# A fused ViT block in fp32: attention scores two tiles to a PSUM bank in lockstep, and TensorE's identity adds moved to GpSimd

**Profile.** One profiled execution on the slowest core, in us unless ns is written; L12 is line 12 of the kernel. 1 busy time (PEld: TensorE's weight loads), 2 busy tenths in 40 slices (PEclk: granted clock), 3 DMA queues, 4 the chain that ended last, 5 costly groups with the idle time before them and its releaser, 6 DMA issues. The chain is left out here.

```text
span 2427.3 us, 64502 instructions
## 1 busy us (share of the span) xinstructions
PE 2061.4 (85%) x13675; PEld 1602.1 (66%) x13675; DVE 2124.1 (88%) x10733; ACT 1608.7 (66%) x5484; POOL 965.2 (40%) x1731
## 2 busy tenths in 40 slices
PE   3577889889888888888888888888888888888898
PEld 2455776667767666766766676676667766766677
DVE  1799999998989999898989989899998989999920
ACT  1355777776767767676767767677776767776642
POOL 2122444443434444343444434344443434444431
PEclk8577898888979888897979989898998989988755
DMA  7643233433422334331344333223443422340000
GB/s 120 72 54 44 35 46 51 57 57 48 57 33 43 52 57 57 48 57 29 46 53 57 53 52 50 40 43 52 57 57 48 57 42 42 46 54 12 5 4 7
DMA packets 153188, 114.97 MB, mean 47 GB/s; under 512 B 13690, under 2 KB 148456, under 8 KB 152776
## 3 DMA queue, kind: packets, MB, share of 16 engines
q1 hardware_dynamic: 152776, 110.50, 33.7%
HBM read 90.98 MB, written 6.49 MB: 40 GB/s over the span
## 5 line engine op out<-in xcount | busy, mean ns | idle before, releaser
L644 DVE MATCH_REPLACE8 left<-top,left 128x198 f32<-128x198 f32 x2400 | 819.4, 345 | 5.6 <-issue 5.6
L581 POOL TENSOR_TENSOR prob<-left,ex 128x198 f32<-128x198 f32 x800 | 485.3, 609 | 843.6 <-DVE left L644 460.1
L631 DVE MAX8 top<-left 128x8 f32<-128x198 f32 x2400 | 771.1, 347 | 0.9 <-issue 0.5
L790 ACT ACTIVATE ex<-pS,nmax 128x198 f32<-128x198 f32 x800 | 341.6, 427 | 210.1 <-DVE left L644 162.6
L631 DVE MAX8 top<-pS 128x8 f32<-128x198 f32 x800 | 286.2, 358 | 159.3 <-issue 149.4
L1014 PE MATMUL pS<-KT,QM 128*128 128x198 f32 x1024 | 294.4, 372 | 119.7 <-ACT ex L790 119.4
L798 ACT ACTIVATE extop<-top,nmax 128x26 f32<-128x26 f32 x800 | 251.4, 314 | 190.3 <-DVE top L631 185.8
L1255 PE MATMUL pT<-ident,prob 128*99 128x128 f32 x1600 | 371.2, 318 | 0.6 <-ACT PT L812 0.6
L1255 PEld LDWEIGHTS pT<-ident,prob 128*99 128x99 f32 x1600 | 253.5, 191 | 99.2 <-issue 81.2
L572 POOL TENSOR_SCALAR hotS<-tok_iota,slotv 96x198 f32<-96x198 f32 x256 | 264.7, 1035 | 88.5 <-ACT slotv L862 84.5
L1067 PE MATMUL pA<-tokWT,X 126*99 126x128 f32 (+1 forms) x1280 | 288.0, 358 | 7.0 <-ACT xn2T L961 3.7
(11 more groups left out here) (160 smaller groups left out, 3333.0 us busy)
## 6 DMA issues: line engine op xcount, KB each, us to landing
X<-in_x_dram SPq DMA_DIRECT2D x192, 150.1 KB
X<-in_x_dram SPq DMA_DIRECT2D x192, 149.3 KB
X<-in_x_dram SPq DMA_DIRECT2D x192, 148.5 KB
QM<-QT SPq DMA_DIRECT2D x256, 24.8 KB, 1.9
HR<-Hs SPq DMA_DIRECT2D x32, 198.0 KB
out_dram<-Y SPq DMA_DIRECT2D x32, 198.0 KB
PT<-in_L_tok_W_dram SPq DMA_DIRECT2D x1, 294.0 KB, 2.7
PT<-in_L_ffn_b_dram SPq DMA_DIRECT2D x6, 8.0 KB
```

The costliest lines, as they stand in the source:

```text
L581: pool.tensor_tensor(prob[:, q.buf, :], left[:, q.buf, :], ex[:, q.buf, :], ALU.mult) \
L631: dve.max(top[:, q.buf, 8 * r:8 * r + 8], src).then_inc(top_found[r], 1)
L644: dve.match_replace(left[:, q.buf, :], what, src, TAKEN).then_inc(taken[r], 1)
L790: act.activation(ex[:, q.buf, :], pS[q.par][:, 0:L], ACT.Exp, bias=nmax[:, q.buf:q.buf + 1]) \
```

**Old kernel.**

| | before |
|---|---|
| time, median of 3 runs | 2428.51 us (2413.65 to 2433.69) |
| time of the profiled execution | 2429.03 us |
| span of the profiled execution | 2427.3 us |
| VectorE (DVE) busy | 2124.1 us, 88% |
| TensorE (PE) busy, matmuls | 2061.4 us, 85% |
| ScalarE (ACT) busy | 1608.7 us, 66% |
| GpSimd (POOL) busy | 965.2 us, 40% |
| idle time of VectorE ahead of the first scan of a tile, put down to "issue" | 149.4 us |
| mean granted TensorE clock | 0.849 |

**Reference program.**

```python
out = jnp.concatenate([cls, tokens], axis=1) + pos          # h: (64, 198, 128), cls_tok ahead of it
...
attn = jnp.einsum('bhle,bhse->bhls', Q, K) / scale           # 8 heads of 16
k = min(int(FACTOR * math.log(L)), L)                        # 26
topv, top_idx = jax.lax.top_k(attn, k)
sm = jax.nn.softmax(topv, axis=-1)
attn_w = jnp.zeros_like(attn).at[bi, hi, li, top_idx].set(sm)
out = jnp.einsum('bhls,bhse->bhle', attn_w, V)
...
affinity = jax.nn.softmax(logits, axis=-1).transpose(0, 2, 1)
gating, index = jax.lax.top_k(affinity, k)                   # 24 tokens for each expert
...
h = h + attention(layernorm(h))
h = h + experts(layernorm(h))
```

**Change tried.** Scores are made by pairs: the tiles `t` and `t + 1` share a bank, in its two halves, and a bank is written again once the pair before last has been read. The first unit of a step has three tiles, each other unit two. VectorE takes the tiles of a unit through all four rounds in lockstep, and ScalarE takes the exponentials of a unit after the scans of its last tile, then the sums of the unit before. TensorE transposes a tile 4 slots later instead of 6. The three adds by identity matmuls become element-wise adds on GpSimd (`h_added`, `h1_added`, `y_added`). The normaliser's products with the identity move from slot 8 to slot 10, and the two 128-row ones become transposes. The second layer norm and the output projection move one or two slots back (its statistics from slot 16 to 18, the normalised `xn2` from 20 to 22, its transposed copy from 23 to 24). The code of ScalarE's other pieces moves into a function `others(s, t)`, and that of VectorE's into `after(s, t)`; apart from the slots and the semaphores named here they are as they were.

```diff
@@ -59,11 +59,12 @@
     PAIRS = T // 2 + 1
     NT = T * NG
     TAILR = 64 // H
-    EMBED = (4, 4, 3, 3, 3, 3, 2, 2)
+    EMBED = (3, 3, 3, 3, 2, 2, 2, 2)
     NB = 5
-    PE_LAG = 6
+    PE_LAG = 4
+    UNITS = [(0, 1, 2)] + [(t, t + 1) for t in range(3, T, 2)]
     HOT_SLOTS = (15, 16, 18, 20, 22, 24)
-    EV_LAG = 6
+    EV_LAG = 4
     assert L == 198 and T == 25 and T % NB == 0 and G * H * TAILR == 128
...
+                self.cols = slice(256 * self.side, 256 * self.side + L)
...
@@ -399,8 +403,8 @@
                     p = s.parity(1)
                     settle(sp, s.group(1) + 1, s.group(1) - 1)
-                    sp.wait_ge(h_copied, s.group(1) + 1)
-                    sp.wait_ge(proj_done, past(s.group(1) - 1))
+                    sp.wait_ge(h_added, s.group(1) + 1)
+                    sp.wait_ge(h1_added, past(s.group(1) - 1))
                     sp.dma_start(HR[p][:, :, :], Hs[:, :, :]).then_inc(hr_copied, 16)
                 if s.runs(-1):
                     load_x(s)
...
@@ -540,7 +544,29 @@
                         pool.wait_ge(os_copied, g + 1)
                         pool.wait_ge(proj_done, past(g))
                         pool.tensor_tensor(OT[:, :, :], OS[:, :, :], RI[:, :, :], ALU.mult).then_inc(o_made, 1)
-                    if t == 18 and s.runs(2):
+                    if t == 8 and s.runs(0):
+                        g = s.group(0)
+                        if s.known() and g == 0:
+                            pool.wait_ge(posb_ready, 1)
+                        pool.wait_ge(h_copied, g + 1)
+                        pool.tensor_tensor(Hs[:, :, :].rearrange("p (i c) d -> p i c d", i=G),
+                                           Hs[:, :, :].rearrange("p (i c) d -> p i c d", i=G),
+                                           posb[:, :, :].rearrange("p (a c) d -> p a c d", a=1)
+                                           .broadcast_to([LC, G, 2, D]), ALU.add).then_inc(h_added, 1)
+                    if t == 14 and s.runs(4):
+                        p, g = s.parity(4), s.group(4)
+                        pool.wait_ge(y_copied, g + 1)
+                        pool.wait_ge(h1_added, g + 1)
+                        pool.tensor_tensor(Y[:, :, :], Y[:, :, :], H1[p][:, :, :], ALU.add).then_inc(y_added, 1)
+                    if t == 17 and s.runs(2):
+                        p, g = s.parity(2), s.group(2)
+                        pool.wait_ge(h1_copied, g + 1)
+                        pool.wait_ge(hr_copied, 16 * (g + 1))
+                        pool.tensor_tensor(H1[p][:, :, :], H1[p][:, :, :], HR[p][:, :, :], ALU.add).then_inc(h1_added, 1)
+                    if t == 20 and s.runs(2):
                         refine(mv2, rstd2, var2_exp, newton2, s.group(2))
...
@@ -621,13 +647,13 @@
             def found(q, r):
-                settle(dve, q.n + 1, q.n - NB + 1)
+                settle(dve, q.n + 1 + q.t % 2, q.n + 1, q.n - NB + 1)
                 if r == 0:
-                    dve.wait_ge(scored, q.n + 1)
+                    dve.wait_ge(scored, q.n + 1 + q.t % 2)
                     dve.wait_ge(sum_made, past(q.n - NB + 1))
                 else:
                     dve.wait_ge(taken[r - 1], q.n + 1)
-                src = pS[q.par][:, 0:L] if r == 0 else left[:, q.buf, :]
+                src = pS[q.bank][:, q.cols] if r == 0 else left[:, q.buf, :]
                 dve.max(top[:, q.buf, 8 * r:8 * r + 8], src).then_inc(top_found[r], 1)
...
+                for ts in UNITS:
+                    tiles = [q for q in map(s.tile, ts) if q.valid]
+                    for r in range(4):
+                        for q in tiles:
+                            found(q, r)
+                        if r < len(ts) and len(ts) == 3:
+                            between(s, ts[r])
+                        elif r % 2 == 0 and len(ts) == 2:
+                            between(s, ts[r // 2])
+                        for q in tiles:
+                            take(q, r)
+                        if r in (0, 1, 3) and len(ts) == 3:
+                            after(s, ts[min(r, 2)])
+                        elif r % 2 == 1 and len(ts) == 2:
+                            after(s, ts[r // 2])
             all_steps(body, dve)
...
-                    if q.valid:
+                for u, ts in enumerate(UNITS):
+                    tiles = [q for q in map(s.tile, ts) if q.valid]
+                    before = [q for q in map(s.tile, UNITS[u - 1] if u else (-2, -1)) if q.valid]
+                    for q in tiles:
                         act.wait_ge(top_found[0], q.n + 1)
                         act.wait_ge(sum_made, past(q.n - NB + 1))
                         act.activation(nmax[:, q.buf:q.buf + 1], top[:, q.buf, 0:1], ACT.Copy, scale=-1.0) \
                            .then_inc(nmax_made, 1)
+                    for q in tiles:
                         act.wait_ge(nmax_made, q.n + 1)
-                        act.wait_ge(taken[0], q.n + 1)
+                        act.wait_ge(taken[0], tiles[-1].n + 1)
                         act.wait_ge(prob_made, past(q.n - NB + 1))
-                        act.activation(ex[:, q.buf, :], pS[q.par][:, 0:L], ACT.Exp, bias=nmax[:, q.buf:q.buf + 1]) \
+                        act.activation(ex[:, q.buf, :], pS[q.bank][:, q.cols], ACT.Exp, bias=nmax[:, q.buf:q.buf + 1]) \
                            .then_inc(exp_made, 1)
-                    if o.valid:
+                    for o in before:
                         act.wait_ge(top_found[3], o.n + 1)
                         if o.t == 0:
@@ -797,180 +1002,8 @@
                         act.wait_ge(sum_made, past(o.n))
                         act.activation(extop[:, :], top[:, o.buf, 0:KEEP], ACT.Exp, bias=nmax[:, o.buf:o.buf + 1],
...
-            def score(q, par):
-                pe.wait_ge(exp_made, past(q.n - 1))
-                if q.t == 0:
-                    pe.wait_ge(k_copied, q.group + 1)
+            def score(q):
                 qm, k = QM[q.gpar], KT[q.gpar]
-                dst = pS[q.par]
+                dst = pS[q.bank][:, q.cols]
                 if q.kind == "full":
                     pe.matmul(dst[:, 0:L], qm[:, q.img, q.head, 0:128], k[:, q.img, :], start=True, stop=True) \
                       .then_inc(scored, 1)
             def body(s):
                 for t in range(T):
                     q, m = s.tile(t), s.tile(t - PE_LAG)
-                    if q.valid:
+                    if q.valid and q.pair_starts:
+                        pe.wait_ge(exp_made, past(q.n - (1 if t == 1 else 2)))
                         if t == 0:
+                            pe.wait_ge(k_copied, q.group + 1)
                             pe.wait_ge(q_spread[q.gpar], 16 * H * (s.rounds(1) + 1))
                             pe.wait_ge(tail_made, s.group(1) + 1)
-                        score(q, s.par)
+                        score(q)
+                        if t:
+                            score(s.tile(t + 1))
...
                         for n in range(sum(EMBED[:t]), sum(EMBED[:t + 1])):
-                            r, part = divmod(n, QS + 1)
+                            r, part = divmod(n, QS)
                             i, c = divmod(r, 2)
                             dst = pA[0:LC, r * D:r * D + D]
-                            if part < QS:
-                                kp = min(SH, P - SH * part) * CP
-                                lo = XPAD + P * (LC * c - 2) + SH * part
-                                src = X[0:kp, i, lo:lo + P * (LC - 1) + 1:P]
-                                ins = pe.matmul(dst, src, tokWT[0:kp, part, :], start=part == 0, stop=False)
-                            else:
-                                ins = pe.matmul(dst, ident[0:LC, 0:LC], posb[:, c, :], start=False, stop=True)
+                            kp = min(SH, P - SH * part) * CP
+                            lo = XPAD + P * (LC * c - 2) + SH * part
+                            src = X[0:kp, i, lo:lo + P * (LC - 1) + 1:P]
+                            ins = pe.matmul(dst, src, tokWT[0:kp, part, :], start=part == 0, stop=part == QS - 1)
                         if t == len(EMBED) - 1:
                             ins.then_inc(embedded, 1)
...
-                    if t == 8 and s.runs(2):
+                    if t == 10 and s.runs(2):
                         g = s.group(2)
                         if s.runs(0):
@@ -1100,9 +1130,8 @@
                         pe.wait_ge(rwide_made, g + 1)
                         for i in range(G):
                             lo = i * (T // G)
-                            pe.matmul(pA[:, i * L:i * L + 128],
-                                      rwide[:, lo:lo + H, :].rearrange("p h e -> p (h e)"),
-                                      ident[:, :], start=True, stop=True)
+                            pe.transpose(pA[:, i * L:i * L + 128],
+                                         rwide[:, lo:lo + H, :].rearrange("p h e -> p (h e)"), ident[:, :])
...
```

(154 more changed lines are left out.)

268 lines of the change are left out of this document (170 added, 98 removed).

**After the run.** Run time went up by 2.0%.

The changed kernel takes 2470.4 us (median of 4 runs, 2466.91 to 2475.78), the kernel before 2421.59 us beside it. The ratio is 1.0203, 95% interval 1.0172 to 1.0234: the change makes the kernel slower by 2%. The profiled execution spans 2466.1 us, 38.8 us more than before.

The account below looks back on a forecast made before the run. The prediction took VectorE's top-26 scans to bound the kernel and summed 2428 - 80 won + 25 given back = 2373 us; it forecast 2375 us, range 2305 to 2440.

Parts of the forecast that it names:

- VectorE bounds the kernel, and 136 us of idle time are all that can be won: Body, 100 to 2300 us: VectorE's top-26 scans, busy 2063.77 of 2200 us, set the time; better feeding wins at most about 136.
- Lets scores run a pair of tiles ahead, so a burst may last about twice as long: Start of each two-image group: scores lead by two tiles instead of one, so TensorE bursts may double before VectorE runs dry.
- The stretch from which the burst was read: A group's start, 1125 to 1130 us: TensorE busy without a break at clock 0.50, VectorE working 2.78 of 5 us.
- 80 us won: VectorE's gaps where groups begin: 60% of the 136 us of idle time was expected to be won by better feeding.
- 25 us given back: Slots 15 to 22 and the later layer-norm slots: an allowance of 25 us for short waits, with ScalarE nearly full.
- The feared backlog of ScalarE: Slots 15 to 22: ScalarE, busy 4.81 of 5 us, must sum each tile about one tile sooner and might stall VectorE.
- The opposite case that was named: ScalarE's backlog and the later attention-to-second-norm chain stall VectorE some 4 us per group, 128 us, ending near 2475; slower: chance 0.19.
- 160 us of matmuls taken off TensorE, much of it in bursts: TensorE: removing three identity adds takes away 52.8 + 49.9 + 57.5 = 160 us, much of it in bursts where groups begin.
- GpSimd's adds at 1.3 us, hidden: GpSimd: 96 added 99x512 adds at 1.3 us each, 126 us in all, nearly all hidden as it is busy 910.89 of 2200.

**Why the prediction was wrong.**

It forecast 2375 us and a faster kernel; the time was 2470.4 us, 2% slower than before.

**The main cause: the later second norm makes TensorE late, and mostly slow, at the opening of each step.** Every step opens with a block of TensorE work (scores of tile 0, embedding, experts, a transpose), and the scores of the next tiles are issued behind it. Along with the add of `h` on GpSimd, the second layer norm moved two slots later. Its normalised rows end 5.9 us after tile 21's first scan instead of 2.5, and TensorE begins the opening's embedding 2.0 us later. On the way it waits 173.4 us in all for GpSimd's products, one of which (2.35 us per group) stands behind that norm's refinement; with the transposes put back to 6 slots behind the scores this wait went, and 82.2 us of waiting for the normalised rows themselves came in its place. VectorE's stall ahead of tiles 0 to 2 (its idle time there, the mean of 24 of the 32 groups) went from 2.02 to 5.40 us per group, 108 us in 32 groups.

The granted clock has a share in this. Before, 13 of the 24 openings ran at 2.4 GHz and VectorE stalled 0.06 us in each; in the other 11 (mean clock 0.58) it stalled 4.34 us. After, 2 ran at 2.4 GHz (2.23 us) and 22 at a mean of 0.54 (5.68 us). By an estimate from these means, 1.8 of the added 3.4 us would have come with as many fast openings as before, and 1.6 go with their loss. The later slots bring both, but what lowers the clock there no run shows.

Four runs show the parts. With nothing but those slots moved in the kernel before, the time rose by 151 us to 2574.77, and no opening was left at full clock. With the old slots and TensorE's add of `h` put back in the changed kernel, 12 were at full clock and the opening stall fell to 3.53 us, so 1.87 of the added 3.38 us go with the later chain; the kernel took 2445.48 us, still 1.0% more than before, since 1.31 us of new stalls per group came up ahead of tiles 15 and 21. The other 1.51 stay with the rest of the change. Lockstep is the likely reason, not shown: VectorE has one scan of 0.36 us to do there until the scores of both next tiles are made. But the loss does not need it: with one tile to a bank, the staggered scans and the lag of 6 slots put back, and the adds and the later slots kept, the kernel took 2488.48 us. Last, with the scores of tiles 1 and 2 issued ahead of the opening block, the changed kernel took 2390.02 us, 80 us less and 1.5% faster than before. Of that, 75 us are the smaller opening stall, at the same mean clock up to those scores (0.56 against 0.58), so they are the order.

**VectorE bounds the kernel, and 136 us of idle time are all that can be won: it holds.** Its work is 66.1 us per group before and after; the difference is stalls.

**"Lets scores run a pair of tiles ahead, so a burst may last about twice as long": this is the step that failed.** It holds inside a step, where at most 0.1 us of idle time is left ahead of any tile from 3 on. It does not hold at its head, where the burst is: the pair of tiles 1 and 2 shares its bank with the pair just before tile 0, and in TensorE's order its scores stand behind slot 0's block. The depth of the buffer says nothing about a producer that meets other work first. The stretch from which the burst was read, 1125 to 1130 us at clock 0.50, was also taken for the rule: it lies at one of the 11 slow openings, and the 13 fast ones had next to no stall to win.

On the order itself, the Trainium skill, page "PSUM — Partial Sum Buffer", section "Engine vs sequencer instructions", states that matmuls start and complete in program order. The trace agrees: the scores began at 924.10 us, right behind the transpose that stands ahead of them.

**80 us won: nearly right in size, wrong in place.** 2.18 us per group, 70 us, were won ahead of tiles 9 and 10, not at the opening. That it came near 80 is luck. At those tiles TensorE had waited 62.6 us in all for the eviction of `Hs` before the normaliser's products, and with those in slot 10 it waits 3.1 us; that the shorter wait is what ended the stall is read from the traces and not tested by itself.

**25 us given back: the mis-sized term.** The prediction set this sum aside for short waits of ScalarE and "the later layer-norm slots". The feared backlog of ScalarE shows nowhere (under 0.1 us of idle time at each of tiles 15 to 22), but the opening stall gave back 108 us. The opposite case that was named, a later chain to the second norm costing some 4 us in each group and 2475 us in the end, is close to what happened, by that half of its reason.

**160 us of matmuls taken off TensorE, much of it in bursts: true of the rows, not of the time.** TensorE's busy time fell by 33 us, at a mean granted clock of 0.797 instead of 0.849. Fewer matmuls did not bring the scores sooner, since TensorE came later to the opening and ran most openings at the lower clock.

**GpSimd's adds at 1.3 us, hidden: the size was right.** They took 1.27 us each. That they are hidden is not shown by a run of their own, but the later slots without the adds cost 151 us, more than the whole change.

**What to carry to other kernels.**

When work moves to an idle engine, follow the chain that it lengthens to the next point where a busy engine must wait for it; the new operation's own 1.27 us told nothing of the 2.0 us by which TensorE came late to its heaviest block. Where scores feed the bounding engine, put them first among the work of their slot, above all at the head of a loop's step, before making the buffer deeper. A wait that is large in the new profile may be only the first of two on the same path: with TensorE's 173 us wait for GpSimd gone, 82 us of it came back as a wait for the next link. And one stretch is not every step: look whether the steps are alike, in stall and in granted clock, before a row of one is taken for all 32.

**What the runs showed of the hardware.**

The granted clock did not follow the amount of work in a simple way: with 160 us of matmuls gone the mean clock fell from 0.849 to 0.797. It fell at the openings above all: the first expert layer's 1024 matmuls, which stand there in part, took 362 ns each instead of 296, while the second layer's took 285 instead of 283 (the kernel before, then the changed one):

```profile
L1038 PE MATMUL pD<-XG,w1s 128*128 128x48 f32 x1024 | 150.3, 296 | 0.0
...
L1038 PE MATMUL pD<-HID,w2s 128*128 128x48 f32 x1024 | 138.8, 283 | 0.0
...
L1067 PE MATMUL pD<-XG,w1s 128*128 128x48 f32 x1024 | 201.1, 362 | 0.0
...
L1067 PE MATMUL pD<-HID,w2s 128*128 128x48 f32 x1024 | 139.7, 285 | 0.0
```

Nor does the mean clock order the times: with the scores of tiles 1 and 2 issued first the changed kernel ran at 0.815 in 2390 us, with the add of `h` put back on TensorE at 0.83 in 2445 us.

The normaliser's two fp32 products with the identity stood as 128 instructions of 432 ns in the trace before (43.1 us); as transposes they are 64 of 342 ns:

```profile
L1103 PE MATMUL pA<-ident,rwide 128*128 128x128 f32 x128 | 43.1, 432 | 62.6 <-ACT Hs L832 62.6
...
L1133 PE MATMUL pA<-ident,rwide 128*128 128x128 f32 x64 | 21.9, 342 | 3.1 <-ACT Hs L837 3.1
```

That is half the time. The Trainium skill, page "TensorE: Matmul & The Clock Gate", section "Terms", calls the transpose mode 4 times faster for FP32; here it was 2 times, and the measurement decides.
